# Second cross-attention: straight batches, early first keys and values, and projections in 128x32 pieces

## The chip, the cores and the metric

The kernel runs on one core of a Trainium2 chip. The metric is device microseconds of one launch; the median of three runs before the change is 1045.87 us (1045.58 to 1046.82). The names used below: PE is the matmul engine (TensorE), PEld its weight loads, DVE is VectorE, ACT ScalarE, POOL GpSimd, and SP issues the DMAs.

## The reference

The model is a two-layer perceiver in f32. Each layer is a cross-attention, a self-attention and a mixture of experts, each added to `x` (8 batches x 64 queries x 256) after a layer norm without weights. The change concerns the fourth of the six stages, the cross-attention of layer 1, over a context of 8 x 1601 x 256:

```python
def _L1_xattn_ref(x, context, Wq, Wk, Wv):      # 32 heads of 8
    q = x @ Wq.T
    k_raw = context @ Wk.T
    v_raw = context @ Wv.T
    q = q.reshape(b, n, NHEADS, HEAD_DIM).transpose(0, 2, 1, 3)
    kv = jnp.concatenate([k_raw, v_raw], axis=-1)
    kv = kv.reshape(b, m, NHEADS, HEAD_DIM, 2)
    k = kv[..., 0].transpose(0, 2, 1, 3)
    v = kv[..., 1].transpose(0, 2, 1, 3)
    q = _rmsnorm(q)                              # over the 8 values of a head
    k = _rmsnorm(k)
    scores = jnp.einsum('bhnd,bhmd->bhnm', q, k) * HEAD_DIM ** (-0.5)
    attn = jax.nn.softmax(scores, axis=-1)
    out = jnp.einsum('bhnm,bhmd->bhnd', attn, v)
    return out.transpose(0, 2, 1, 3).reshape(b, n, NHEADS * HEAD_DIM)
...
x = x + _L1_xattn_ref(_layernorm(x, axis=-1), ctx_2048, L1_xattn_Wq, L1_xattn_Wk, L1_xattn_Wv)
```

## The kernel before, in words

Each engine has its own program, written out by hand; semaphores join them. There is no scheduler: the order in the code is the order in which an engine takes its instructions.

The context of a batch is 13 tiles of 128 positions (`KT`, the last one with 65), and for the keys it is cut into `NCH` = 4 chunks of 4, 3, 3 and 3 tiles. SP loads a chunk at a time into `big`, which also holds the values `v1` and the queries `q1T` (DMA queue, L526).

The inner unit is the step `t` of `batch` (L921). In a step PE issues, one after the other: `scores` of tile t+1 (L887, eight matmuls of 32 rows of the array each, in four row groups); in the first two steps of a chunk `project_keys`, half (m = 0 or 1) of the keys of the chunk after next (L852, two matmuls 128x128 by 384 or 512 columns); `project_values` of tile t+4 (L871, two matmuls 128x128 by 256); in the third step of a chunk `mean_squares` (L862, four matmuls 128x32); and `mix` of tile t (L902, sixteen matmuls 128x32 by 128, in four column groups). Step 0 also turns and step 1 folds the result of the batch before (L911, L916). The fourth step of the first chunk has scores, values and mix alone. An f32 matmul stands as two records in the trace, each with its own weight load.

ACT computes exp of the scores (`exp`, L1235, two halves of 1024 columns), the squares of a chunk's keys (`square`, L1219), and in the third step of a chunk the reciprocal root for its heads as Ln and Exp in `r_heads` (`norm`, L1226 and L1228). SP then spreads the roots of 16 heads over the 128 partitions with four DMAs (`spread`, L539), and DVE multiplies keys and roots to `k1n` (`norm_k`, L1584). That stands in the second step of the chunk before, and behind it on DVE stand a copy of keys (`copy_k`, L1575) and one of values (`copy_v`, L1589). `scores` of a chunk's first tile waits for `k1_normed`, each `scores` for `p1_ready` (exp of the tile before).

Batches 0 to 5 run in a `Fori` loop of three turns with two batches each on PE, ACT, DVE and POOL; the last two batches are straight code. SP is straight throughout.

Ahead of the loop, after `layernorm(4)` (transposes L605, copies L1128 and L1437), PE projects the queries (L840), the keys of chunk 0 (L852), takes the mean squares of the queries (L953), then projects values, takes the mean squares of chunk 0 and 1, and so on. DVE copies the queries (L1628), ACT takes their roots (L1212, L1214), DVE scales them (L1635), and POOL builds the block form `q1bd` of a batch (`queries`, L1367).

The layer norm on DVE begins when the last expert of the stage before is added to `x` (L1774).

Of the kernel before, what the change touches and what calls it, by code (L numbers as in the profile page):

```python
# [22 lines left out]
ALU = mybir.AluOpType  # L23
# [8 lines left out]
P = 128  # L32
B, S, D = 8, 64, 256
T = B * S
# [96 lines left out]
def build(nc, a, out, stages=(1, 2, 3, 4, 5, 6)):  # L131
    with ExitStack() as ctx:
# [177 lines left out]
        q1_r = sem("q1_r")  # L310
        q1_normed = sem("q1_normed")
# [286 lines left out]
        def _(pe):  # L598
            def layernorm(stage):
# [6 lines left out]
                mm.then_inc(xn_turned, 1)  # L606
                pe.wait_ge(xnT_act, s + 1)
# [227 lines left out]

            def l1_xattn():
                pe.wait_ge(w1_loaded, 16)
# [5 lines left out]

                def project_keys(b, j, m):

                    w, n = chunk_width(j), b * NCH + j
                    if m == 0:
                        pe.wait_ge(ctxc_loaded[j], 16 * (b + 1))
                    if not (isinstance(n, int) and n == 0):
                        pe.wait_ge(r1_ln, n + 2)  # L850
# [3 lines left out]
                    mm.then_inc(k1_projected, 1)  # L854

                def mean_squares(b, j):
                    w = chunk_width(j) // 2
                    pe.wait_ge(k1_squared, b * NCH + j + 1)
                    for m in range(DC):
                        for k in range(2):  # L860
                            q = 32 * (2 * m + k)
                            mm = pe.matmul(bank[0][q:q + 32, 0:w], const("sum8"), sq1[:, m, k * w:(k + 1) * w],  # L862
                                           start=True, stop=True)
                    mm.then_inc(k1_meaned, 1)

                def project_values(b, t):
                    j = chunk_of(t)
                    if not (isinstance(b, int) and b * KT + t == 0):
                        pe.wait_ge(v1_copied, b * KT + t)
# [1010 lines left out]
```

## Time and profile before

| what | value |
|---|---|
| median of 3 runs | 1045.87 us (1045.58 to 1046.82) |
| profiled execution | 1045.91 us, span 1043.9 us |
| PE busy | 953.3 us, 91% of the span |
| PEld busy | 672.6 us, 64% |
| DVE, ACT busy | 426.4 us, 429.3 us (41% each) |
| POOL busy | 34.2 us, 3% |
| mean granted clock of PE | 0.951 |
| stage of the change | first scores at 437.20 us, last steps around 880 us |

The timeline gives for each merged piece its start in us from the start of the span, its length, engine, line, operation, output<-input, shapes and count, and in brackets the idle time of the engine ahead of it with what ended it. Matmuls overlap in the array, so a piece's length runs past the start of the next; what a group costs is the distance from its start to the next start, called a slot below. "<-issue" stands for idle time that nothing in the profile explains.

### The profile page before, as it was taken

What the parts mean: (1) busy time and instruction counts of PE and PEld (TensorE: products, weight loads), DVE (VectorE), ACT (ScalarE), POOL (GpSimd) and SP (SyncE); (2) the same over time, 40 slices, a digit from 0 to 9 for tenths busy, and PEclk for the clock granted to TensorE, in tenths of its full rate; (3) what the DMA queues carried; (4) which work ended last, traced back from release to release, by engine and by line L of the source; (5) the groups of instructions that cost most, each with busy time, mean ns of one, the idle gap of its engine ahead of it and who ended that gap; (6) DMA issues with size and microseconds to landing.
All of it is one profiled execution on the core that took longest, in us unless ns stands there. A gap on an engine that the chain in (4) does not pass through costs nothing.

```text
span 1043.9 us, 23332 instructions
## 1 busy us (share of the span) xinstructions
PE 953.3 (91%) x9088; PEld 672.6 (64%) x9088; DVE 426.4 (41%) x915; ACT 429.3 (41%) x745; POOL 34.2 (3%) x56
## 2 busy tenths in 40 slices
PE   3999997899999797799998999899999997669997
PEld 2899996667767554466665666566666665455654
DVE  4677668344445445232322232223223231444444
ACT  1566661223223111355554555465555555231210
POOL 0111110000000000000000000000000000300000
PEclk9999998899999898899998999999999999688999
DMA  3222222021130021313331333323233323000220
GB/s 106 52 57 57 57 59 87 1 81 40 40 100 26 0 76 65 56 32 68 67 65 42 61 72 62 73 37 69 61 67 68 68 31 99 1 2 31 75 75 35
DMA packets 57509, 57.95 MB, mean 56 GB/s; under 512 B 13149, under 2 KB 53597, under 8 KB 56285
## 3 DMA queue, kind: packets, MB, share of 16 engines
q1 hardware_dynamic: 57436, 56.87, 22.9%
q8 instruction: 60, 0.98, 0.4%
q14 instruction: 13, 0.10, 0.0%
HBM read 41.81 MB, written 0.52 MB: 41 GB/s over the span
## 4 chain that ended last, share of the span: by engine, by line
PE 88%; DVE 5%; ACT 3%; issue 2%; DMA 1%; SPq 0%; DVEq 0%; POOL 0%; ACTq 0%; POOLq 0%
PE banks L887 11%; PE banks L852 10%; PE banks L902 9%; PE banks L871 9%; PE banks L779 9%; PE banks L726 6%; PE banks L786 4%; PE banks L688 4%; PE banks L763 3%; PE banks L744 3%; PE banks L681 2%; PE banks L635 2%; PE banks L644 2%; PE banks L756 2%; PE banks L862 1%
## 5 line engine op out<-in xcount | busy, mean ns | idle before, releaser
L1235 ACT ACTIVATE wa<-banks 128x1024 f32<-128x1024 f32 x192 | 186.1, 1021 | 161.1 <-PE banks L887 161.1
L887 PE MATMUL banks<-q1bd,k1n 32*128 32x256 f32 (+1 forms) x1664 | 122.5, 409 | 14.3 <-issue 9.1
L871 PE MATMUL banks<-w,big 128*128 128x256 f32 x416 | 111.9, 392 | 0.5 <-DVE big L1589 0.5
L852 PE MATMUL banks<-big,w 128*128 128x384 f32 (+1 forms) x256 | 109.0, 551 | 0.4 <-ACT r_heads L1226 0.4
L902 PE MATMUL banks<-wa,big 128*32 128x128 f32 x3072 | 103.2, 275 | 0.0
L871 PEld LDWEIGHTS banks<-w,big 128*128 128x128 f32 x416 | 76.3, 191 | 40.3 <-issue 21.5
L887 PEld LDWEIGHTS banks<-q1bd,k1n 32*128 32x128 f32 (+1 forms) x1664 | 75.6, 185 | 38.5 <-issue 25.5
L902 PEld LDWEIGHTS banks<-wa,big 128*32 128x32 f32 x3072 | 80.4, 110 | 26.7 <-issue 24.4
L779 PE MATMUL banks<-xnT,wgu 128*128 128x512 f32 (+1 forms) x200 | 92.2, 615 | 0.0
L1589 DVE COPY big<-banks 128x256 f32<-128x256 f32 x104 | 44.1, 424 | 113.4 <-PE banks L871 113.3
L852 PEld LDWEIGHTS banks<-big,w 128*128 128x128 f32 x256 | 44.9, 195 | 44.6 <-issue 32.4
L779 PEld LDWEIGHTS banks<-xnT,wgu 128*128 128x128 f32 (+1 forms) x200 | 37.8, 190 | 46.6 <-issue 45.8
L726 PE MATMUL banks<-xnT,wa 128*128 128x512 f32 x128 | 59.3, 618 | 1.0 <-ACT xnT L1128 1.0
L1575 DVE COPY paT<-banks 128x512 f32<-128x512 f32 (+1 forms) x32 | 20.0, 625 | 72.9 <-PE banks L852 72.9
L688 PEld LDWEIGHTS banks<-v,probs0T 128*128 128x128 f32 x400 | 48.7, 192 | 1.4
L1182 ACT ACTIVATE kaT<-banks 128x512 f32<-128x512 f32 x16 | 9.6, 597 | 90.8 <-PE banks L726 90.8
L1774 DVE SCALAR_TENSOR_TENSOR x_sb<-banks,we,x_sb 128x256 f32<-128x256 f32 x100 | 41.5, 477 | 12.9 <-PE banks L786 11.3
L688 PE MATMUL banks<-v,probs0T 128*128 128x33 f32 x400 | 46.7, 272 | 0.0
L1575 DVE COPY pa<-banks 128x384 f32<-128x384 f32 x32 | 17.8, 556 | 70.0 <-PE banks L852 70.0
L726 PEld LDWEIGHTS banks<-xnT,wa 128*128 128x128 f32 x128 | 25.3, 199 | 30.5 <-issue 30.1
L605 PE MATMUL banks<-cst,xn 128*128 128x128 f32 x48 | 12.0, 426 | 31.8 <-DVE xn L1434 24.6
L1473 DVE TENSOR_REDUCE m_tile<-banks 128x8 f32<-128x1024 f32 x26 | 31.8, 1225 | 11.6 <-PE banks L663 11.6
(247 smaller groups left out, 1241.7 us busy)
## 6 DMA issues: line engine op xcount, KB each, us to landing
big<-in_ctxT SPq DMA_DIRECT2D x24, 384.0 KB, 4.1
qaT<-r_heads SPq DMA_DIRECT2D x96, 96.0 KB, 3.2
wa<-in_wa SPq DMA_DIRECT2D x8, 1024.0 KB, 4.8
wgu<-in_gu SPq DMA_DIRECT2D x17, 256.0 KB, 2.6
big<-in_ctxT SPq DMA_DIRECT2D x8, 512.0 KB, 4.8
qaT<-r_heads SPq DMA_DIRECT2D x32, 128.0 KB, 3.8
ctx_k<-in_ctxT SPq DMA_DIRECT2D x27, 128.0 KB, 2.0
ctx_v<-in_ctxT SPq DMA_DIRECT2D x26, 128.0 KB, 2.1
```

Of the source, the lines that this page charges most:

```text
L688: mm = pe.matmul(bank[3][:, g * w:(g + 1) * w], probs0T[:, g, :], v0[:, g, :], start=True, stop=True)
L726: mm = pe.matmul(bank[3 * u + j], w[:, o:o + HDA], xnT[:, c, :], start=(c == 0), stop=(c == DC - 1))
L779: mm = pe.matmul(bank[2 * (k % 2) + j][0:width, :], wgu[k][:, c, j, 0:width], xnT[:, c, :], start=(c == 0), stop=(c == DC - 1))
L786: mm = pe.matmul(bank[4 + 2 * (k % 2) + t // 2][:, (t % 2) * D:(t % 2 + 1) * D], hid[k][0:width, t * P:(t + 1) * P], wdn[k][0:width, :], s ...
L852: mm = pe.matmul(bank[m][:, 0:w], w1[:, 1, c, m * P:(m + 1) * P], ctxc[j][:, :, c, :], start=(c == 0), stop=(c == DC - 1))
L871: mm = pe.matmul(bank[2][:, 0:D], ctxc[j][:, t - CHUNK[j], c, :], w1[:, 2, c, :], start=(c == 0), stop=(c == DC - 1))
L887: mm = pe.matmul(bank[4 + q][0:keys, m * 256:(m + 1) * 256], k1n[j % 2][own, m, o:o + keys], q1bd[u][own, m, :, :].rearrange("p h q -> p ( ...
L902: mm = pe.matmul(bank[3][32 * q:32 * q + 32, s * P:(s + 1) * P], v1[0:keys, j % 2, t - CHUNK[j], g, :], p1_half(t, half)[0:keys, at:at + P ...
L1235: act.activation(p1_half(t, m)[0:keys, :], pair[2 + m][0:keys, :], ACT.Exp, scale=HD1 ** -0.5).then_inc(p1_ready, 1)
L1575: v.tensor_copy(k1f[j % 2][:, m, 0:w], bank[m][:, 0:w]).then_inc(k1_copied, 1)
L1589: v.tensor_copy(v1[:, j % 2, t - CHUNK[j], :, 0:2 * HD1], bank[2][:, 0:D].rearrange("p (g j) -> p g j", g=G1))\
L1774: ins = v.scalar_tensor_tensor(x[:, t, :], bank[4 + 2 * (k % 2) + t // 2][:, (t % 2) * D:(t % 2 + 1) * D], we[:, t, bass.ds(e, 1)], x[:, t ...
```

## The change

It has three parts. First, the loops over batches on PE, ACT, DVE and POOL become Python loops: all eight batches are straight code. Second, each 128x128 projection matmul of keys and of values becomes four matmuls of 128x32, one for each group of 32 output partitions. Third, the first keys and the first four values move ahead of `layernorm(4)` on PE (`l1_xattn_ahead`), into banks of their own; their copies move from DVE to ACT (`l1_xattn_keys`, `l1_xattn_values`); the mean squares of chunk 0 come right after the transposes of the layer norm; and the roots and the scaling of the queries are made in two parts, batch 0 first.

```diff
+            def project_keys(b, j, m):
...
+                for c in range(DC):
+                    for q in range(4):
+                        own = slice(q * QR, (q + 1) * QR)
+                        mm = pe.matmul(key_bank(n, m)[own, 0:w], w1[:, 1, c, m * P + q * QR:m * P + (q + 1) * QR],
+                                       ctxc[j][:, :, c, :], start=(c == 0), stop=(c == DC - 1), skip_group_check=True)
...
+            def project_values(b, t):
...
+                for c in range(DC):
+                    for q in range(4):
+                        own = slice(q * QR, (q + 1) * QR)
+                        mm = pe.matmul(value_bank(b, t)[own], ctxc[j][:, t - CHUNK[j], c, own], w1[:, 2, c, :],
+                                       start=(c == 0), stop=(c == DC - 1), skip_group_check=True)
...
+            def l1_xattn_ahead():
+                pe.wait_ge(w1_loaded, 16)
+                for m in range(DC):
+                    project_keys(0, 0, m)
+                pe.wait_ge(e_added, N1 + 1)
+                for t in range(4):
+                    project_values(0, t)
...
-                    for c in range(DC):
-                        mm = pe.matmul(bank[m][:, 0:w], w1[:, 1, c, m * P:(m + 1) * P], ctxc[j][:, :, c, :],
-                                       start=(c == 0), stop=(c == DC - 1))
...
-                    for c in range(DC):
-                        mm = pe.matmul(bank[2][:, 0:D], ctxc[j][:, t - CHUNK[j], c, :], w1[:, 2, c, :],
-                                       start=(c == 0), stop=(c == DC - 1))
...
                 for m in range(DC):
-                    project_keys(0, 0, m)
+                    project_keys(0, 1, m)
                 pe.wait_ge(q1_squared, 1)
...
-                with pe.Fori(0, B // 2 - 1) as i:
-                    for u in range(2):
-                        batch(i * 2 + u, u, True)
-                batch(B - 2, 0, True)
-                batch(B - 1, 1, False)
+                for b in range(B):
+                    batch(b, b % 2, b + 1 < B)
...
-                layernorm(4)
+                l1_xattn_ahead()
+                layernorm(4, lambda: mean_squares(0, 0))
...
+            def l1_xattn_keys():
+                w = chunk_width(0)
+                for m in range(DC):
+                    act.wait_ge(k1_projected, m + 1)
+                    act.activation(k1f[0][:, m, 0:w], bank[2 + m][:, 0:w], ACT.Copy).then_inc(k1_copied, 1)
...
+                norm(0, 0)
                 act.wait_ge(q1_projected, 1)
...
-                square(0, 0)
+                square(0, 1)
                 act.wait_ge(q1_meaned, 1)
-                mean_rsqrt(q1r, 6, T, 2).then_inc(q1_r, 1)
-                norm(0, 0)
-                square(0, 1)
+                act.activation(q1r[:], pair[3].rearrange("p (m q) -> p m q", m=DC), ACT.Ln, bias=eps[:, 1:2]).then_inc(q1_ln, 1)
+                act.wait_ge(q1_ln, 1)
+                act.activation(q1r[:, :, 0:S], q1r[:, :, 0:S], ACT.Exp, scale=-0.5).then_inc(q1_r, 1)
+                act.activation(q1r[:, :, S:], q1r[:, :, S:], ACT.Exp, scale=-0.5).then_inc(q1_r, 1)
                 norm(0, 1)
...
-                layernorm(4)
+                l1_xattn_keys()
+                layernorm(4, l1_xattn_values)
...
+                norm_k(0, 0)
                 v.wait_ge(q1_squared, 1)
```

PE, start of the stage, before: L605 are the transposes of the layer norm, L840 queries, L852 keys, L953 the queries' mean squares, L871 values, L862 mean squares of keys, L887 scores.

```order
L605 MATMUL banks<-cst,xn 128x128 x8
L840 MATMUL banks<-xnT,w 128x512 x4
L852 MATMUL banks<-big,w 128x512 x4
L953 MATMUL banks<-va,cst 128x512 x2
L871 MATMUL banks<-w,big 128x256 x2
L862 MATMUL banks<-kaT,cst 32x256 x4
L871 MATMUL banks<-w,big 128x256 x2
L852 MATMUL banks<-big,w 128x384 x4
L871 MATMUL banks<-w,big 128x256 x4
L862 MATMUL banks<-kaT,cst 32x192 x4
L887 MATMUL banks<-q1bd,k1n 128x256 x8
L965 UNCONDITIONAL_BRANCH
```

And after, where these are L606, L896, L859, L978, L880, L869 and L912:

```order
L859 MATMUL banks<-big,w 32x512 x16
L880 MATMUL banks<-w,big 32x256 x32
L606 MATMUL banks<-cst,xn 128x128 x8
L869 MATMUL banks<-kaT,cst 32x256 x4
L896 MATMUL banks<-xnT,w 128x512 x4
L859 MATMUL banks<-big,w 32x384 x16
L978 MATMUL banks<-va,cst 128x512 x2
L869 MATMUL banks<-kaT,cst 32x192 x4
L912 MATMUL banks<-q1bd,k1n 128x256 x16
```

The keys of chunk 0 and four tiles of values stand ahead of the transposes, their mean squares behind them, and no branch follows the first scores (the two groups of eight stand as sixteen).

PE, a chunk's second and third step in the settled batches, before (L902 is the mix):

```order
L852 MATMUL banks<-big,w 128x384 x2
L869 REGISTER_ALU
L871 MATMUL banks<-w,big 128x256 x2
L902 MATMUL banks<-wa,big 32x128 x16
L883 REGISTER_ALU
L887 MATMUL banks<-q1bd,k1n 128x256 x8
L869 REGISTER_ALU
L871 MATMUL banks<-w,big 128x256 x2
L862 MATMUL banks<-kaT,cst 32x192 x4
```

And after, where the mix is L927:

```order
L859 MATMUL banks<-big,w 32x384 x8
L880 MATMUL banks<-w,big 32x256 x8
L927 MATMUL banks<-wa,big 32x128 x16
L912 MATMUL banks<-q1bd,k1n 128x256 x8
L880 MATMUL banks<-w,big 32x256 x8
L869 MATMUL banks<-kaT,cst 32x192 x4
L927 MATMUL banks<-wa,big 32x128 x16
```

Keys and values are now eight matmuls of 32 output partitions where there were two of 128, and the register operations for the loop's counters are gone; the order of the groups is the same.

DVE, from the layer norm of the stage on, before (L1434 and L1437 are the norm, L1628 the copy of the queries, L1575 key copies, L1589 value copies, L1635 the scaling of the queries, L1584 `norm_k`):

```order
L1434 TENSOR_SCALAR xn<-x_sb,mv,rstd 128x256 x4
L1437 COPY xnT<-banks 128x512
L1628 COPY big<-banks 128x512 x2
L1575 COPY paT<-banks 128x512 x2
L1589 COPY big<-banks 128x16x16
L1635 TENSOR_TENSOR big<-big,zaT 128x1024
L1589 COPY big<-banks 128x16x16
L1575 COPY pa<-banks 128x384 x2
L1589 COPY big<-banks 128x16x16 x2
L1584 TENSOR_TENSOR k1n<-paT,qaT 128x1024
```

And after (L1459, L1462, L1609 `norm_k`, L1654 queries, L1600 key copies, L1661 scaling):

```order
L1459 TENSOR_SCALAR xn<-x_sb,mv,rstd 128x256 x4
L1462 COPY xnT<-banks 128x512
L1609 TENSOR_TENSOR k1n<-paT,qaT 128x1024
L1654 COPY big<-banks 128x512 x2
L1600 COPY pa<-banks 128x384 x2
L1661 TENSOR_TENSOR big<-big,zaT 128x2x64
L1661 TENSOR_TENSOR big<-big,zaT 128x2x448
```

`norm_k` of chunk 0 moved from the end of this row to a place ahead of the copies of the queries; the copies of the first keys and values left DVE.

## Rows read from the trace of the kernel before

**Rows 1.** The page: the chain that ended last, its shares of the span by engine

```profile
PE 88%; DVE 5%; ACT 3%; issue 2%; DMA 1%; SPq 0%; DVEq 0%; POOL 0%; ACTq 0%; POOLq 0%
```

**Rows 2.** Timeline, PE, batch starts: start us, us, what, [idle before <-releaser]

```profile
555.66 2.09 PE L887 MATMUL banks<-q1bd,k1n 32*128 32x256 f32 x16 [2.81 <-issue]
...
613.31 1.15 PE L887 MATMUL banks<-q1bd,k1n 32*128 32x256 f32 x16
...
671.16 2.09 PE L887 MATMUL banks<-q1bd,k1n 32*128 32x256 f32 x16 [3.13 <-issue]
...
782.03 1.15 PE L887 MATMUL banks<-q1bd,k1n 32*128 32x256 f32 x16
...
836.74 1.15 PE L887 MATMUL banks<-q1bd,k1n 32*128 32x256 f32 x16
```

**Rows 3.** Timeline, PE, settled stretch of the seventh batch

```profile
808.74 1.13 PE L871 MATMUL banks<-w,big 128*128 128x256 f32 x4
809.80 0.53 PE L862 MATMUL banks<-kaT,cst 128*32 128x192 f32 x8
810.15 1.06 PE L902 MATMUL banks<-wa,big 128*32 128x128 f32 x32
811.14 1.15 PE L887 MATMUL banks<-q1bd,k1n 32*128 32x256 f32 x16
812.21 1.98 PE L852 MATMUL banks<-big,w 128*128 128x512 f32 x4
814.03 1.03 PE L871 MATMUL banks<-w,big 128*128 128x256 f32 x4
814.99 1.08 PE L902 MATMUL banks<-wa,big 128*32 128x128 f32 x32
816.00 1.15 PE L887 MATMUL banks<-q1bd,k1n 32*128 32x256 f32 x16
```

**Rows 4.** Timeline, PE and ACT, the light step

```profile
795.56 1.15 PE L887 MATMUL banks<-q1bd,k1n 32*128 32x256 f32 x16
...
796.80 1.94 ACT L1235 ACTIVATE wa<-banks 128x1024 f32<-128x1024 f32 x2 [0.83 <-PE banks L887]
...
798.79 0.74 PEld L887 LDWEIGHTS banks<-q1bd,k1n 32*128 32x128 f32 x16 [0.28 <-ACT wa L1235]
```

**Rows 5.** Timelines, DVE and PE, first chunk's keys and the scores behind them

```profile
776.99 1.23 DVE L1584 TENSOR_TENSOR k1n<-paT,qaT 128x1024 f32<-128x1024 f32 x1 [3.29 <-DMA qaT<-r_heads]
...
778.56 1.15 PE L887 MATMUL banks<-q1bd,k1n 32*128 32x256 f32 x16
...
831.50 1.22 DVE L1584 TENSOR_TENSOR k1n<-paT,qaT 128x1024 f32<-128x1024 f32 x1 [3.09 <-DMA qaT<-r_heads]
...
833.27 1.15 PE L887 MATMUL banks<-q1bd,k1n 32*128 32x256 f32 x16
```

**Rows 6.** Timeline, all engines, start of the second cross-attention

```profile
413.89 0.60 ACT L1128 ACTIVATE xnT<-banks 128x512 f32<-128x512 f32 x1 [4.16 <-PE banks L605]
...
421.40 1.29 DVE L1628 COPY big<-banks 128x512 f32<-128x512 f32 x2 [6.82 <-ACT va L1255]
...
426.74 1.06 ACT L1214 ACTIVATE zaT<-zaT 128x1024 f32<-128x1024 f32 x1
...
428.19 0.42 ACT L1228 ACTIVATE r_heads<-r_heads 128x256 f32<-128x256 f32 x1
...
429.27 2.05 POOL L1367 TENSOR_TENSOR q1bd<-cst,big 128x512 f32<-128x512 f32 x2 [17.16 <-DVE big L1635]
...
429.87 0.56 DVE L1575 COPY pa<-banks 128x384 f32<-128x384 f32 x1 [0.41 <-PE banks L852]
...
431.75 0.84 ACT L1219 ACTIVATE kaT<-pa 128x768 f32<-128x768 f32 x1 [3.14 <-DVE pa L1575]
...
435.88 1.23 DVE L1584 TENSOR_TENSOR k1n<-paT,qaT 128x1024 f32<-128x1024 f32 x1 [1.78 <-DMA qaT<-r_heads]
...
437.20 2.09 PE L887 MATMUL banks<-q1bd,k1n 32*128 32x256 f32 x16 [3.11 <-issue]
```

More of the change, by code:

```diff
@@ new lines, in mean_squares @@
+            def mean_squares(b, j):
+                w = chunk_width(j) // 2
+                pe.wait_ge(k1_squared, b * NCH + j + 1)
+                for m in range(DC):
+                    for k in range(2):
+                        q = 32 * (2 * m + k)
+                        mm = pe.matmul(key_bank(b * NCH + j, 0)[q:q + 32, 0:w], const("sum8"), sq1[:, m, k * w:(k + 1) * w],
+                                       start=True, stop=True)
+                mm.then_inc(k1_meaned, 1)
+            def project_values(b, t):
+                j = chunk_of(t)
+                if not (isinstance(b, int) and b == 0 and t < 4):
+                    pe.wait_ge(v1_copied, b * KT + t)
+                for c in range(DC):
[3 more added lines that the diff above has]
+                                       start=(c == 0), stop=(c == DC - 1), skip_group_check=True)
+                mm.then_inc(v1_projected, 1)
@@ L842, in l1_xattn @@
                 mm.then_inc(q1_projected, 1)
[L844 to L850, printed above, removed]
-                    for c in range(DC):
-                        mm = pe.matmul(bank[m][:, 0:w], w1[:, 1, c, m * P:(m + 1) * P], ctxc[j][:, :, c, :],
-                                       start=(c == 0), stop=(c == DC - 1))
[L854 to L869, printed above, removed]
-                    for c in range(DC):
-                        mm = pe.matmul(bank[2][:, 0:D], ctxc[j][:, t - CHUNK[j], c, :], w1[:, 2, c, :],
-                                       start=(c == 0), stop=(c == DC - 1))
-                    mm.then_inc(v1_projected, 1)
                 def scores(b, t, u):
@@ L881, in scores @@
                         pe.wait_ge(q1bd_ready, b + 1)
[L882 removed]
+                    if b * KT + t > 0:
                         pe.wait_ge(p1_ready, (b * KT + t) * 2)
@@ new lines, in square, with norm @@
+            def square(b, j):
+                w = chunk_width(j)
+                act.wait_ge(k1_copied, (b * NCH + j + 1) * 2)
+                act.activation(sq1[:, :, 0:w], k1f[j % 2][:, :, 0:w], ACT.Square).then_inc(k1_squared, 1)
+            def norm(b, j):
+                n, w = b * NCH + j, chunk_width(j) // 2
+                act.wait_ge(k1_meaned, n + 1)
+                if not (isinstance(n, int) and n == 0):
+                    act.wait_ge(r1_spread, n * 64)
+                act.activation(r1_heads[:, 0:w], bank[2 if isinstance(n, int) and n == 0 else 0][:, 0:w], ACT.Ln, bias=eps[:, 1:2]).then_inc(r1_ln, 1)
+                act.wait_ge(r1_ln, n + 1)
+                act.activation(r1_heads[:, 0:w], r1_heads[:, 0:w], ACT.Exp, scale=-0.5).then_inc(r1_ready, 1)
@@ L1369, in queries @@
                         .then_inc(q1bd_ready, 1)
+                pool.wait_ge(q1_normed, 1)
                 queries(0, 0)
+                pool.wait_ge(q1_normed, 2)
                 queries(1, 1)
-                with pool.Fori(0, B // 2 - 1) as i:
-                    for u in range(2):
-                        pool.wait_ge(s1_scored, (i * 2 + u + 1) * 2 * KT + 2)
-                        queries(i * 2 + u + 2, u)
+                for b in range(2, B):
+                    pool.wait_ge(s1_scored, (b - 1) * 2 * KT + 2)
+                    queries(b, b % 2)
             def l1_attn():
@@ L1630, in l1_xattn @@
                 for m in range(DC):
[L1631 to L1632 removed]
+                    copy_k(0, 1, m)
                 v.wait_ge(q1_copied, 1)
[L1634 to L1648 removed]
+                for k, own in enumerate((slice(0, S), slice(S, T))):
+                    v.wait_ge(q1_r, k + 1)
+                    v.tensor_tensor(q1T[:, :, own], q1T[:, :, own], q1r[:, :, own], ALU.mult).then_inc(q1_normed, 1)
+                for b in range(B):
+                    batch(b, b + 1 < B)
                 norm_batch(B)
```

83 lines of the change are left out of this document (31 added, 52 removed).

## The prediction

> **What bounds the kernel now.** I read the page first. The chain that ended last lies 88% on PE (TensorE) [rows 1], so only time on PE, or time in which PE waits, can move the end. I went to the second cross-attention (441 to 885 us), where all edits sit, and read the timeline of PE there for one settled stretch [rows 3], then what stands at the ends of batches [rows 2], then the light step and who releases it [rows 4], then the DVE waits for spread reciprocal roots [rows 5], last the start of the stage on all engines [rows 6]. The reader should see this in them: inside a batch PE runs without a gap; two batch ends, and two only, have a gap in front of them that no engine explains ("issue"), followed by matmuls of double length; and the stage starts with a long serial chain in which PE mostly waits.
>
> **Part 1, the loop becomes straight code.** A settled batch lasts 836.74 - 782.03 = 54.71 us [rows 2]. The loop of three turns with two batches each has two back edges, at 555.66 and 671.16. The gaps there are 2.81 and 3.13 us, printed in the brackets of those rows. After each, PE's granted clock is at the lower of its two levels, as the first 16 score matmuls show with 2.09 us for 1.15 [rows 2]: PE had just stood still. The batch from 555.66 to 613.31 lasts 57.65, so it lost 2.94; the two from 671.16 to 782.03 last 110.87, so they lost 110.87 - 109.42 = 1.45. Together 2.81 + 3.13 + 2.94 + 1.45 = 10.3 us. The exit of the loop at 782.03 and the boundary at 836.74 are already straight and have neither gap nor long matmuls, so I take all 10.3 as removed. What could be late there instead is code supply for a longer program; see the rivals. **10.3.**
>
> **Part 2, keys and values in 128x32 pieces.** A column streamed by these matmuls, in the count of profile records (each f32 matmul is two), follows from rows 3. Write a slot as start to next start, c for the time of a column, e for what a 128x128 group pays when it comes straight after the scores (which use the array in 32-row tiles), x for what it pays when a 128x32 group follows. Values after scores: 809.80 - 808.74 = 1.06 = 4*256*c + e + x. Values after keys: 814.99 - 814.03 = 0.96 = 4*256*c + x. Keys of 512 after scores: 814.03 - 812.21 = 1.82 = 4*512*c + e. So e = 0.10, c = 0.84 ns, 4*256*c = 0.86, x = 0.10. The mix, which already consists of 128x32 pieces, streams 32 records of 128 columns, four side by side: 8*128*c = 0.86. Its slot is 1.01 after a 128x128 group (816.00 - 814.99) and 0.99 after the 128x32 mean squares (811.14 - 810.15) [rows 3]. So four pieces side by side cost as much streaming as one whole matmul, and for 128x32 work the entry costs about 0.02, not 0.10: there is only a quarter of the weights to load before the first columns can run.
>
> After the change keys, values, mean squares and mix all use the array alike, so in each step: keys 1.39 to 1.31 (e falls from 0.10 to 0.02), values 0.96 to 0.86 (x gone), mix 1.01 to 0.99. That is 0.20 us in a step with keys; a step of values and mean squares gains the same (1.06 to 0.88 and 0.02 at the mean squares). Scores, and the switches before and after them, stay.
>
> How many steps? 12 of the 13 in a batch. The thirteenth is the light one, with values and mix alone (the fourth of a chunk of four tiles): 798.79 - 795.56 = 3.23, and there exp on ACT, which starts 1.24 us after the scores and lasts 1.94, ends 0.05 before the next scores, whose weight load waited for it [rows 4]. ACT ends last, so nothing is gained. The next lightest step goes from 3.47 (1.07 + 1.06 + 0.35 + 0.99) to 3.27, still above 3.23. Seven batches x 12 x 0.20 = 16.8. In the last batch only five of the early steps count, since from its seventh step on the end hangs on exp and on a spread: 1.0. **17.8.**
>
> The wait that appears: DVE's norm_k for the first chunk of the next batch stands behind the spread DMAs. It ended at 776.99 + 1.23 = 778.22 with the scores at 778.56, and at 831.50 + 1.22 = 832.72 with the scores at 833.27 [rows 5]. These are the smallest and nearly the largest slack of seven such places: 0.34 and 0.55 us. From the moment that ACT releases the spread to these scores PE has three steps, each shorter by 0.20, so 0.60: the slack is used up and PE waits 0.05 to 0.26 us, about 0.9 us over seven. Behind norm_k on DVE stand a key copy and a value copy; PE needs the latter one slot after the scores, which covers it. **-0.9.** Bounds of part 2: if an entry by pieces costs what an entry by 128x128 costs (0.10), a step gains 0.12, so 10.7, and no DMA wait arises; above, nothing in the rows offers more than 0.20.
>
> **Part 3, early first keys and values.** Before, norm(0,0) came late: ACT's second r_heads operation ended 428.19 + 0.42 = 428.61, the spread landed and norm_k ran at 435.88 (7.27 later) and PE's scores(0,0) at 437.20 [rows 6]. Now keys(0,0) and the four first values run on PE while DVE and ACT still do the end of the FFN and the layer norm, and mean squares (0,0) right after the transposes. The copies on ACT delay the layer norm by some 0.4 us, bounded by one 512-wide copy (0.60), and PE, busy with the last values, is back at about that time. So norm(0,0) is queued on ACT behind the copy of xnT, 413.89 + 0.60 = 414.5 plus that, and its two operations (the second took 0.42, the first I put at the same) end at about 415.5. The chain from there, each from rows 6:
> - spread, 7.27: 422.8, then norm_k 1.23: 424.0.
> - DVE has the copies of q1T (1.29) and two key copies (0.56 each) behind norm_k: 426.5. The queries themselves are ready by about 420 and wait.
> - ACT: square(0,1) 0.84, Ln over 1024 columns 1.06, first Exp part about 0.3: 428.8.
> - DVE scales the first 64 queries, about 0.3; POOL builds q1bd, 2.05 / 2 = 1.03: scores(0,0) at 430.4.
> **437.2 - 430.4 = 6.8.** norm(0,1) is now behind the queries' Exp, its spread lands near 437.5, before its norm_k is due. Bounds: nothing (the chain through q1 costs as much as it did), and 9 if the spread, alone on its queue, takes 6 us.
>
> **Sum.** 10.3 + 17.8 - 0.9 + 6.8 = 34.0. The profiled execution took 1045.91 us around a span of 1043.9, against the median of 1045.87: 2.0 us lie outside of the span. 1043.9 - 34.0 + 2.0 = 1011.9.
>
> **The rivals.**
> - A, entry by pieces is as dear as before: a step gains 0.12 only. Speaks for it that the 0.02 is a difference of two slots near the grain of the rows. 84 + 5 steps x 0.08 = 7.1 back, 0.9 of wait saved: 1018.1. Chance 0.13.
> - B, the spread DMAs become the bound of each batch: they have been seen to vary, and every 0.1 us later is paid at seven places in full. With 1.4 us more at each, 9.8: 1021.7. Chance 0.08.
> - C, the back-edge time comes back as stalls for code at other places: 1022.2. Against it, the straight batches show none. Chance 0.07.
> - D, the start gains nothing, as DVE's order (norm_k, then the queries) holds the queries up: 1018.7. Chance 0.07.
> - E, slower: four pieces that stream the same columns do not run side by side as well as those of the mix. There are 64 key groups and 104 value groups with four rounds each, 672 rounds; the gain of 34.0 is gone from 51 ns for a round. Place: the slots of keys and values. The mix speaks against it: its 8 rounds of 107 ns streaming fill a slot of 1.01, switch included. If each round took 1.26 times its streaming, 256 rounds of 320 to 430 ns (mean 350) would cost 91 ns more and 416 of 215 ns 56 ns more, 23 + 23 = 46: 1011.9 + 46 = 1058. Chance 0.04.
>
> The Trainium skill (TensorE: Matmul & The Clock Gate, "Measured speedup vs the span model") gives 2.38 times for three column pieces with 512 columns, that is 1.26 times the streaming of one; this is where E's factor could come from, and by it the change would lose. The mix in this trace has 1.01 / 0.86 = 1.17 at most with the mode changes counted in, and its inner part agrees with the full factor of four; I side with the rows.
>
> **How the numbers follow.** The likeliest case has 0.61, at 1011.9, with 1009 to 1016 as its own range. The range that should hold 8 of 10 takes in A and D, most of the first, and the near half of B and C: 1007 to 1023. A difference of 0.2%, about 2 us, is what a measurement can tell from no change. All cases but E are faster by more: faster 0.95, the same 0.01, slower 0.04.
>
> **What the next profile would show.** Part 1: no "issue" gap of 3 us at a batch end, and a clock of 1.00 throughout from the second batch on. Part 2: slots of 1.31 for 384 columns of keys, 0.86 for values, 0.99 for the mix; batches of about 52.5 us (54.7 - 2.4 + 0.15); light step at 3.23; idle time of PE of 0.05 to 0.3 in front of the scores that open a batch, released by DVE's norm_k. Part 3: norm_k(0,0) near 422.8, scores(0,0) near 430.4. I am wrong if value slots stay at 0.96 or grow, if gaps without a releaser appear on PE at regular distances, or if scores(0,0) stay at 437.

## The result and the profile after

The changed kernel takes 1012.45 us (median of 4 runs, 1010.25 to 1013.47) against 1045.72 us before (4 runs, 1043.16 to 1046.82). The ratio is 0.9674 with a 95% interval of 0.9645 to 0.9704. The forecast was 1011.9 us, in a range of 1007 to 1023.

| what | before | after |
|---|---|---|
| profiled execution, its span | 1045.91, 1043.9 us | 1013.47, 1011.6 us |
| PE busy | 953.3 us, 91% | 926.7 us, 92% |
| stage (see below) | 484.43 us | 450.25 us |
| rest of the span behind the stage | 152.2 us | 154.0 us |

The page after, the chain by engine. Before it was 88% on PE [rows 1]:

```profile
PE 79%; ACT 6%; DVE 5%; DMA 4%; issue 2%; SPq 2%; POOL 0%; DVEq 0%; POOLq 0%; ACTq 0%
```

PE has lost share to ACT (3% before), DMA (1%) and the issuing of DMAs on SP (SPq, 0%); DVE has 5% in both. Waits that were hidden now end last in places. The timeline of PE after, a step with keys, the step with mean squares, and a step with 512 key columns, answers to [rows 3] (L912 scores, L859 keys, L880 values, L869 mean squares, L927 mix):

```profile
508.52 1.15 PE L912 MATMUL banks<-q1bd,k1n 32*128 32x256 f32 x16
509.60 1.50 PE L859 MATMUL banks<-big,w 128*32 128x384 f32 x16
510.91 1.05 PE L880 MATMUL banks<-w,big 128*32 128x256 f32 x16
511.77 1.06 PE L927 MATMUL banks<-wa,big 128*32 128x128 f32 x32
512.76 1.15 PE L912 MATMUL banks<-q1bd,k1n 32*128 32x256 f32 x16
513.84 1.07 PE L880 MATMUL banks<-w,big 128*32 128x256 f32 x16
514.72 0.51 PE L869 MATMUL banks<-kaT,cst 128*32 128x192 f32 x8
515.05 1.06 PE L927 MATMUL banks<-wa,big 128*32 128x128 f32 x32
516.03 1.15 PE L912 MATMUL banks<-q1bd,k1n 32*128 32x256 f32 x16
517.11 1.92 PE L859 MATMUL banks<-big,w 128*32 128x512 f32 x16
518.85 1.05 PE L880 MATMUL banks<-w,big 128*32 128x256 f32 x16
```

Start to start: keys of 384 columns 510.91 - 509.60 = 1.31, values behind them 0.86, mix 0.99, values behind scores 514.72 - 513.84 = 0.88, keys of 512 columns 1.74. The light step, which answers to [rows 4], and the place where a batch opens, which answers to [rows 5], in the same timeline:

```profile
501.06 1.15 PE L912 MATMUL banks<-q1bd,k1n 32*128 32x256 f32 x16
...
504.28 1.15 PE L912 MATMUL banks<-q1bd,k1n 32*128 32x256 f32 x16 [0.20 <-ACT wa L1260]
...
528.94 0.42 ACT L1238 ACTIVATE r_heads<-r_heads 128x256 f32<-128x256 f32 x1
...
536.19 1.06 PE L927 MATMUL banks<-wa,big 128*32 128x128 f32 x32
...
536.21 1.23 DVE L1609 TENSOR_TENSOR k1n<-paT,qaT 128x1024 f32<-128x1024 f32 x1 [3.53 <-DMA qaT<-r_heads]
537.49 1.15 PE L912 MATMUL banks<-q1bd,k1n 32*128 32x256 f32 x16 [0.24 <-DVE k1n L1609]
```

The light step takes 504.28 - 501.06 = 3.22 and waits for exp. At 537.49 PE waits for `norm_k`, which DVE could start only when the spread had landed. The mix ahead of the wait has a slot of 1.30 for 0.99, so the wait costs 0.3 us; the brackets show less than what is lost. PE's waits between 440 and 835 us, summed by releaser (us in total, times, longest):

```profile
PE banks L912 <- DVE k1n L1609: 1.9, 6, 0.4
PE banks L912 <- ACT wa L1260: 1.6, 8, 0.2
```

Seven batches open in this stretch. The seventh wait, of 0.14 us, is too short for this view.

The start of the stage, all engines, answers to [rows 6]:

```profile
414.47 0.42 ACT L1238 ACTIVATE r_heads<-r_heads 128x256 f32<-128x256 f32 x1
...
421.72 1.23 DVE L1609 TENSOR_TENSOR k1n<-paT,qaT 128x1024 f32<-128x1024 f32 x1 [7.66 <-DMA qaT<-r_heads]
422.86 1.28 DVE L1654 COPY big<-banks 128x512 f32<-128x512 f32 x2
424.06 1.01 DVE L1600 COPY pa<-banks 128x384 f32<-128x384 f32 x2
...
427.83 1.05 POOL L1391 TENSOR_TENSOR q1bd<-cst,big 128x512 f32<-128x512 f32 x1 [76.26 <-DVE big L1661]
...
429.03 2.09 PE L912 MATMUL banks<-q1bd,k1n 32*128 32x256 f32 x16 [2.50 <-POOL q1bd L1391]
```

### The profile page after: what moved, and what is told of

Read it like the earlier page. It is cut to its first block, busy times and chain, and to the rows that moved or that the text cites. A ratio compares the mean times of both kernels' runs of the same rounds, so it can differ in the third digit from the quotient of the medians.

```text
span 1011.6 us, 26788 instructions
## 1 busy us (share of the span) xinstructions
PE 926.7 (92%) x11104; PEld 636.3 (63%) x11104; DVE 424.0 (42%) x910; ACT 430.6 (43%) x749; POOL 34.2 (3%) x56
## 4 chain that ended last, share of the span: by engine, by line
PE 79%; ACT 6%; DVE 5%; DMA 4%; issue 2%; SPq 2%; POOL 0%; DVEq 0%; POOLq 0%; ACTq 0%
PE banks L912 10%; PE banks L782 9%; PE banks L859 8%; PE banks L880 6%; PE banks L927 6%; PE banks L729 6%; PE banks L789 4%; PE banks L691 4%; DMA qaT<-r_heads 4%; ACT wa L1260 3%; PE banks L766 3%; PE banks L747 3%; PE banks L684 3%; PE banks L638 2%; PE banks L647 2%
## 5 line engine op out<-in xcount | busy, mean ns | idle before, releaser
L912 PE MATMUL banks<-q1bd,k1n 32*128 32x256 f32 (+1 forms) x1664 | 120.6, 404 | 11.5 <-ACT wa L1260 6.0
L880 PE MATMUL banks<-w,big 128*32 128x256 f32 x1664 | 109.3, 381 | 0.0
L859 PE MATMUL banks<-big,w 128*32 128x384 f32 (+1 forms) x1024 | 103.4, 523 | 0.0
L927 PE MATMUL banks<-wa,big 128*32 128x128 f32 x3072 | 101.5, 273 | 0.0
L912 PEld LDWEIGHTS banks<-q1bd,k1n 32*128 32x128 f32 (+1 forms) x1664 | 74.9, 182 | 36.2 <-ACT wa L1260 14.1
L927 PEld LDWEIGHTS banks<-wa,big 128*32 128x32 f32 x3072 | 87.5, 110 | 15.3 <-issue 1.0
L880 PEld LDWEIGHTS banks<-w,big 128*32 128x32 f32 x1664 | 50.0, 110 | 58.7 <-issue 38.0
L859 PEld LDWEIGHTS banks<-big,w 128*32 128x32 f32 x1024 | 27.1, 110 | 51.2 <-issue 51.2
L1600 DVE COPY pa<-banks 128x384 f32<-128x384 f32 x32 | 17.7, 556 | 67.2 <-PE banks L859 67.2
L1600 DVE COPY paT<-banks 128x384 f32<-128x384 f32 (+1 forms) x30 | 18.6, 620 | 53.0 <-PE banks L859 52.7
L1179 ACT ACTIVATE probs0T<-banks 128x512 f32<-128x512 f32 x50 | 27.1, 595 | 20.3 <-PE banks L684 20.3
```

What stands on the lines that cost most here:

```text
L859: mm = pe.matmul(key_bank(n, m)[own, 0:w], w1[:, 1, c, m * P + q * QR:m * P + (q + 1) * QR], ctxc[j][:, :, c, :], start=(c == 0), stop=(c ...
L880: mm = pe.matmul(value_bank(b, t)[own], ctxc[j][:, t - CHUNK[j], c, own], w1[:, 2, c, :], start=(c == 0), stop=(c == DC - 1), skip_group_c ...
L912: mm = pe.matmul(bank[4 + q][0:keys, m * 256:(m + 1) * 256], k1n[j % 2][own, m, o:o + keys], q1bd[u][own, m, :, :].rearrange("p h q -> p ( ...
L927: mm = pe.matmul(bank[3][32 * q:32 * q + 32, s * P:(s + 1) * P], v1[0:keys, j % 2, t - CHUNK[j], g, :], p1_half(t, half)[0:keys, at:at + P ...
L1600: v.tensor_copy(k1f[j % 2][:, m, 0:w], bank[m][:, 0:w]).then_inc(k1_copied, 1)
```

## The experiments

Whole-kernel times scatter by some us for reasons outside the stage (last section), so I compare kernels by the stage itself. It is cut at four events of the profiled execution: the first DVE statistics of `layernorm(4)`, the first turn of a result (one per batch), the eighth turn, and the first DVE statistics of `layernorm(5)`. "Behind" is from there to the end of the span. Each kernel has one profiled execution, so the parts of the stage come without an interval; after and after_again, the same kernel twice, differ by 0.07 us in the stage.

| kernel | median us (runs) | start to first turn | seven batches | tail | stage | behind |
|---|---|---|---|---|---|---|
| before | 1045.72 (4) | 40.59 | 393.25 | 50.59 | 484.43 | 152.2 |
| after | 1012.45 (4) | 32.15 | 369.12 | 48.98 | 450.25 | 154.0 |
| straight_only | 1036.30 (8) | 39.90 | 383.05 | 50.01 | 472.96 | 159.9 |
| pieces_only | 1034.83 (4) | 39.46 | 382.05 | 49.32 | 470.83 | 158.2 |
| early_only | 1037.66 (10) | 32.16 | 393.69 | 50.55 | 476.40 | 152.0 |
| whole_both | 1023.45 (1) | 32.42 | 382.98 | 49.72 | 465.12 | 150.3 |
| whole_keys | 1019.86 (1) | 32.54 | 377.86 | 49.65 | 460.05 | 152.1 |
| whole_values | 1039.93 (7) | 32.51 | 390.65 | 50.52 | 473.68 | 158.2 |
| pieces_of_64 | 1020.35 (1) | 32.64 | 379.58 | 49.51 | 461.73 | 150.5 |
| spread_half_act | 1030.30 (4) | 32.23 | 387.52 | 51.39 | 471.14 | 150.5 |
| spread_half_pool | 1017.30 (4) | 32.07 | 370.28 | 49.60 | 451.95 | 159.9 |
| fold_late | 1013.40 (1) | 32.07 | 366.62 | 48.94 | 447.63 | 156.5 |
| after_again | 1011.34 (4) | 32.23 | 369.02 | 49.07 | 450.32 | 154.1 |
| packed | 1008.01 (4) | 42.71 | 364.86 | 38.07 | 445.64 | 152.1 |

(packed turns a result three steps later, so its three parts are cut at another point and only its stage compares.)

**Each part alone.** straight_only is the kernel before with nothing but this on PE, and the same on the other three engines:

```diff
-                with pe.Fori(0, B // 2 - 1) as i:
-                    for u in range(2):
-                        batch(i * 2 + u, u, True)
-                batch(B - 2, 0, True)
-                batch(B - 1, 1, False)
+                for b in range(B):
+                    batch(b, b % 2, b + 1 < B)
```

> The kernel before, with only the loops over batches turned into straight code on PE, ACT, DVE and POOL. My theory (the back edges cost gap and clock, 10.3 us, and straight code costs 0.05 in each of six light steps): about 10 us faster than before, 1035.7 us, and no gap of 3 us ahead of a batch. Rival (the time comes back as stalls for code elsewhere in the longer program): no faster than before, gaps without a releaser spread over the batches.

Measured: ratio 0.9916 (0.9894 to 0.9938), stage 11.47 us shorter. All seven batches last 54.71 to 54.77, and PE waits for nothing from the second batch to the eighth.

pieces_only is the kernel before with the pieces alone, loops kept:

```diff
-                        mm = pe.matmul(bank[2][:, 0:D], ctxc[j][:, t - CHUNK[j], c, :], w1[:, 2, c, :], ...
+                        for q in range(4):
+                            own = slice(q * QR, (q + 1) * QR)
+                            mm = pe.matmul(bank[2][own, 0:D], ctxc[j][:, t - CHUNK[j], c, own], w1[:, 2, c, :], ...
```

> The kernel before, with only keys and values projected in 128x32 pieces; loops and the order of the start stay. My theory (each of 89 steps saves one change of array mode and most of the entry after the scores, 0.20 us, less some 0.5 us of waits for the spread): 17 us faster than before, 1028.5 us, both back-edge gaps still there. Rival (entry by pieces as dear as by 128x128, so 0.12 a step): 1035. Rival (pieces do not run side by side when they stream the same columns): slower than before.

Measured: ratio 0.9876 (0.9834 to 0.9918), stage 13.60 us shorter. The timeline of PE, the two back edges:

```profile
549.68 2.09 PE L891 MATMUL banks<-q1bd,k1n 32*128 32x256 f32 x16 [4.08 <-issue]
...
662.04 2.09 PE L891 MATMUL banks<-q1bd,k1n 32*128 32x256 f32 x16 [3.81 <-issue]
```

The gaps have grown from 2.81 and 3.13 [rows 2] to 4.08 and 3.81, with a loop body of more matmuls. The stage gained less than the 17 us expected, and the median of 1034.83 us lies where the rival with 0.12 a step put it. The batches speak against that rival: one without a back edge went from 54.65 to 52.48 us, 2.17 less, where 0.12 a step gives 1.44. The whole time is near the rival's because the back edges got dearer, the batch openings wait for `norm_k` (0.11 to 1.28 us, 3.1 in sum), and the work behind the stage took 158.2 for 152.2 us.

early_only has the early first keys and values and the loops and 128x128 projections of before (the changed kernel with both other edits undone):

```diff
-                for b in range(B):
-                    batch(b, b % 2, b + 1 < B)
+                with pe.Fori(0, B // 2 - 1) as i:
...
-                    for q in range(4):
-                        own = slice(q * QR, (q + 1) * QR)
-                        mm = pe.matmul(value_bank(b, t)[own], ctxc[j][:, t - CHUNK[j], c, own], w1[:, 2, c, :], ...
+                    mm = pe.matmul(value_bank(b, t), ctxc[j][:, t - CHUNK[j], c, :], w1[:, 2, c, :], ...
```

> The kernel after, with 128x128 projections and with the loops of before: only the early first keys and values and the new order of the start are left. My theory (scores of the first tile start 8.2 us earlier, as in the changed kernel, and all behind them moves along): 1037.5 us. Rival (the start gains nothing that the end keeps): 1045.

Measured: ratio 0.9948 (0.9923 to 0.9973), stage 8.03 us shorter, 8.43 of it ahead of the first turn. The back edges are as before, with gaps of 2.98 and 3.08. The expectation was 8.2, against nothing by the rival.

**Whole projections in the changed kernel.** whole_both undoes the pieces and keeps the rest; whole_keys and whole_values undo one of the two:

```diff
-                    for q in range(4):
-                        own = slice(q * QR, (q + 1) * QR)
-                        mm = pe.matmul(key_bank(n, m)[own, 0:w], w1[:, 1, c, m * P + q * QR:m * P + (q + 1) * QR], ...
+                    mm = pe.matmul(key_bank(n, m)[:, 0:w], w1[:, 1, c, m * P:(m + 1) * P], ...
```

> The kernel after, with values again projected as 128x128, keys still in pieces. My theory (what is saved is changes of array mode): each step with keys now changes mode three times ahead of the mix and not once, and costs 0.32 us more than after, 0.12 more than before; the steps without keys are as before (0.20 more than after). With the wait for the spread gone again: 22 us slower than after, 1034.7 us. Rival (each piece is cheaper by itself, whatever stands beside it): only the values' own part comes back, 0.12 in 89 steps less 2.4 us of waits, 1021 us.

> The kernel after, with keys again projected as 128x128, values in pieces. My theory (changes of array mode): in a step with keys the change moves from between values and mix to between keys and values and nothing is saved there, so eight steps of a batch cost 0.20 more than after and the others the same; with the wait for the spread gone (0.4) a batch lasts 52.7 + 1.6 - 0.4 = 53.9 us. Rival (each piece is cheaper by itself): only the keys' own 0.08 comes back, 52.9 us.

> The changed kernel with keys and values both projected by 128x128 matmuls again, so the straight code and the early start without the pieces. Theory (parts add up): a batch takes the 54.71 us that a settled batch took before, the first turn comes at 440.0 to 440.8, the layer norm of the next stage some 14 us later than in the changed kernel, near 872, and the whole takes about 1027. Rival (pieces and straight code need each other): a batch longer than 54.71 by 0.3 us or more. The kernel with whole values took 55.81 and the one with whole keys 53.96 a batch; if the array's mode is what costs, both whole must come out below whole values alone, though more work is whole.

Measured: a batch takes 55.81 with whole values, 53.98 with whole keys, 54.71 with both whole and 52.73 with neither. All three fit the theory that changes of shape cost, and not its rivals. The stage with whole values is 23.4 us longer than after, where 22 was expected, and the rival had about 9. Whole values alone are dearer than both whole by 1.10 us a batch, though less of the work is whole. The timeline of PE in whole_values:

```profile
564.83 1.15 PE L910 MATMUL banks<-q1bd,k1n 32*128 32x256 f32 x16
565.90 1.50 PE L859 MATMUL banks<-big,w 128*32 128x384 f32 x16
567.33 1.13 PE L878 MATMUL banks<-w,big 128*128 128x256 f32 x4
568.39 1.08 PE L925 MATMUL banks<-wa,big 128*32 128x128 f32 x32
569.40 1.15 PE L910 MATMUL banks<-q1bd,k1n 32*128 32x256 f32 x16
```

The values, between two groups in 128x32, take 568.39 - 567.33 = 1.06 for 0.86, the keys ahead of them 1.43 for 1.31, and the mix 1.01 for 0.99: 0.34 for the change into a whole group and back. The timeline of PE in whole_keys has the way back alone:

```profile
563.83 1.56 PE L857 MATMUL banks<-big,w 128*128 128x384 f32 x4
565.32 1.07 PE L878 MATMUL banks<-w,big 128*32 128x256 f32 x16
566.20 1.06 PE L925 MATMUL banks<-wa,big 128*32 128x128 f32 x32
```

The whole keys take 1.49, which is 1.29 of streaming, 0.10 of entry behind the scores and 0.10 ahead of the pieces; the values behind them take 0.88 for 0.86. So leaving a whole group costs 0.12, and going from pieces into one costs the difference, 0.34 - 0.12 = 0.22. What costs is the change of shape between neighbours, and behind the scores the width of what follows.

**Pieces of 64 columns.** Two pieces of 64 in place of four of 32:

```diff
-                    for q in range(4):
-                        own = slice(q * QR, (q + 1) * QR)
+                    for q in range(2):
+                        own = slice(q * 64, (q + 1) * 64)
```

> The kernel after, with the projections in two pieces of 64 output partitions in place of four of 32. Theory 1 (what is saved behind the values is the change between two widths of tile, so 64 wide must change to the 32 wide mix as 128 wide does; the entry after the scores costs by the weights to load, half of 0.10): a step costs 0.15 more than after, a batch 54.1 us. Theory 2 (any tile narrower than the array is the same mode as the mix): a step costs 0.03 more, a batch 53.0 us or less.

Measured: 54.15 a batch in six of the seven, where theory 1 had 54.1 and theory 2 had 53.0 or less. The timeline of PE:

```profile
568.27 1.15 PE L912 MATMUL banks<-q1bd,k1n 32*128 32x256 f32 x16
569.35 1.08 PE L880 MATMUL banks<-w,big 128*64 128x256 f32 x8
570.36 0.53 PE L869 MATMUL banks<-kaT,cst 128*32 128x192 f32 x8
...
572.77 1.94 PE L859 MATMUL banks<-big,w 128*64 128x512 f32 x8
574.54 1.03 PE L880 MATMUL banks<-w,big 128*64 128x256 f32 x8
575.50 1.08 PE L927 MATMUL banks<-wa,big 128*32 128x128 f32 x32
576.52 1.15 PE L912 MATMUL banks<-q1bd,k1n 32*128 32x256 f32 x16
```

Keys of 512 columns behind scores take 1.74 in pieces of 32, 1.77 in pieces of 64 and 1.82 whole [rows 3]. Against 4 x 512 x 0.84 ns = 1.72 of streaming, the entry is 0.02, 0.05 and 0.10. Values ahead of a 128x32 mix take 0.96 in pieces of 64 as whole: for the array, 128x64 and 128x32 are different shapes, and the change costs the values' slot 0.10.

**The wait for the spread.** Two experiments tried to make the spread land earlier by issuing two of its four DMAs from another queue, first ACT's own, then POOL's:

```diff
-                        for k in range(2):
+                        for k in range(1):
...
+                    act.dma_start(r1[:, m, w:2 * w],
+                                  r1_heads[q:q + P // HD1, 0:w].unsqueeze(1).broadcast_to([P // HD1, HD1, w]))\
+                       .then_inc(r1_spread2, 16)
```

> The kernel after, with two of the four DMAs of a spread issued by ACT and the other two by SP, to land earlier. If the wait of 0.3 to 0.5 us ahead of a batch's first scores, the start and the tail hang on SP's four issues one after the other, then 2.5 us in the batches, 1.3 at the start and 0.9 at the tail are gained. Against it stand ACT's own issues (some 0.6 us each by SP's rows, if they occupy ACT as they do SP), which delay the exp behind the roots: hidden in steps with keys, paid once a batch ahead of the light step. I expect 1011 us, from 1008 to 1015. Rival (the spread is bound by the transfer, not by the issue): waits as before, 1012 to 1016.

> The kernel after, with two of the four DMAs of a spread issued by POOL, which is nearly idle, and two by SP. If issue on SP is the bound: no wait of PE ahead of a batch's first scores, start 1.3 and tail 0.9 us earlier, 1008 us. Rival (a DMA that POOL issues takes longer to land than the two issues it saves on SP, 1.3 us): the waits ahead of the batches grow, 1013 to 1025 us.

Measured, from ACT: 1030.3 us, seven batches 387.52, so 55.36 each. I had expected a gain; it is a loss of 2.6 us a batch. The timeline of ACT's queue, ACT and PE:

```profile
534.48 1.91 ACTq L1245 DMA_DIRECT2D qaT<-r_heads  x2
536.49 1.94 ACT L1269 ACTIVATE wa<-banks 128x1024 f32<-128x1024 f32 x2 [2.04 <-issue]
...
538.48 1.09 PE L913 MATMUL banks<-q1bd,k1n 32*65 32x256 f32 x16 [0.33 <-ACT wa L1269]
```

The two DMAs hold ACT for 1.91 us here (1.29 to 3.42 over the 32 pairs of the stage, mean 1.95), and the exp behind them starts 2.04 after the root where it was 0.63. PE pays for it; its waits for exp between 440 and 830 us, 1.6 in sum in the changed kernel, have become:

```profile
PE banks L913 <- ACT wa L1269: 18.0, 18, 2.3
```

The Trainium skill (DMA: Bandwidth & Descriptors, "SWDGE vs HWDGE vs iDMA") sends plain transfers to SP or ACT; this trace shows what ACT pays for that with exp waiting behind. Issued from POOL the stage takes 451.95 against 450.25, and the waits at batch openings are 0.17 to 0.90 in brackets. `norm_k` starts 7.48 us after the root's second operation on the mean of the seven openings, where it was 7.31: the DMAs issued from POOL land no earlier, as the rival said.

fold_late leaves the spread alone and puts work ahead of the wait. The fold of the last result moves from a batch's second step to its eleventh, which lies between the root's release and the opening scores (on DVE `place_batch`, which takes its result, moves along):

```diff
-                        if t == 1:
-                            pe.wait_ge(v1_copied, b * KT + 6)
+                        if t == 10:
+                            pe.wait_ge(v1_copied, min(b * KT + 15, B * KT))
```

> The changed kernel with the fold alone moved, from a batch's second step to its eleventh; the turn stays in the first step. Theory (the spread of the first chunk's roots ends last ahead of the scores that open a batch): the waits of 0.24 to 0.43 us released by norm_k there are gone, the wait of 0.20 us in the light step stays, and a batch takes about 52.3 us. Rival (these waits come from elsewhere, as the copies that stand behind them): they stay at 0.2 to 0.4 us and the batch at 52.7.

Measured: seven batches of 52.37 or 52.38 each, 0.36 us less than 52.73. PE's waits between 440 and 830 us in it:

```profile
PE banks L912 <- ACT wa L1260: 1.6, 8, 0.2
```

Those released by `norm_k` are gone and those of the light step stay. The timeline of fold_late where a batch opens:

```profile
534.96 1.22 DVE L1609 TENSOR_TENSOR k1n<-paT,qaT 128x1024 f32<-128x1024 f32 x1 [2.08 <-DMA qaT<-r_heads]
...
536.67 1.15 PE L912 MATMUL banks<-q1bd,k1n 32*128 32x256 f32 x16
```

`norm_k` ends at 536.18, now 0.49 ahead of the scores.

**Both idle places filled.** packed also moves the turn, from the first step to the light one (the fourth):

```diff
-                        if t == 0:
+                        if t == 3:
                             turn_batch(b)
```

> The changed kernel with two small jobs of PE moved inside a batch: the turn of the last result from a batch's first step to its light step (the fourth), where PE waited 0.20 us for exp anyway, and the fold from its second step to its eleventh, between the root's release and the scores that open the next batch. Nothing of the computation changes. Theory: the 0.3 to 0.5 us that PE waits ahead of batch-opening scores come from a spread that lands too late after a part of PE's work that has grown shorter; with the fold's 0.5 us or so inside that part the wait is gone, and the turn fills the light step. A batch of 52.73 us becomes about 52.1 (0.40 and 0.2 to 0.26 less), the tail after the last turn is shorter by 0.2 to 0.9, and the whole is some 4.5 us faster than the changed kernel in the same call. Rival: PE has no slack to fill, since the moved matmuls cost mode changes at their new places as at the old ones and the light step still hangs on ACT: a batch stays within 0.2 us of 52.73 and the whole within 1.5 us of the changed kernel.

> The changed kernel once more, so that packed can be compared with it on the same chip. Batches of 52.73 us and 1012.4 us; by the scatter seen so far of stages 5 and 6, whose work is the same in all kernels, one execution may lie up to 4 us off.

Measured: packed 1008.01 us (1007.41 to 1012.48) with a ratio to before of 0.9657 (0.9625 to 0.9688); the changed kernel again, 1011.34 us with 0.9689 (0.9643 to 0.9735). By the whole time packed is 3.3 us faster, where some 4.5 was expected, and the intervals overlap. The stage is clearer, though it is one execution each: 445.64 against 450.25 and 450.32, 4.6 shorter. Six of packed's seven batches take 52.10. PE of packed, the light step:

```profile
500.41 1.15 PE L912 MATMUL banks<-q1bd,k1n 32*128 32x256 f32 x16
501.49 1.07 PE L880 MATMUL banks<-w,big 128*32 128x256 f32 x16
502.37 1.06 PE L927 MATMUL banks<-wa,big 128*32 128x128 f32 x32
503.36 0.66 PE L936 MATMUL banks<-cst,zaT 128*128 128x128 f32 x4
503.94 1.15 PE L912 MATMUL banks<-q1bd,k1n 32*128 32x256 f32 x16
```

The turn takes 0.58 where 0.26 of waiting stood. packed is the fastest kernel of this study by the stage, and probably by the whole time.

## Why the prediction was right, and where it was not

The sum of 34.0 stands against 34.18 measured in the stage, but its three terms were off, by 1.2, -2.0 and 1.2, and cancelled. That the sum came out to 0.2 is luck.

| term | predicted | measured in the stage | from |
|---|---|---|---|
| straight code | 10.3 | 11.47 | before - straight_only |
| pieces, wait included | 16.9 | 14.87 | whole_both - after |
| early start | 6.8 | 8.03 | before - early_only |
| all | 34.0 | 34.18 | before - after |

The measured terms come from different pairs of kernels and add up to 34.37.

- **Straight code: right.** The seven batches gave 10.20, as counted from the back edges. The other 1.27 lies at the two ends, 0.69 ahead of the first turn and 0.58 in the tail, and most of it is the scatter of two spreads. Counted from the start of the root's second operation (L1228 before, L1238 after), the first `norm_k` started after 7.69 us in before and after 7.11 in straight_only; the other twelve traces have 7.03 to 7.28. In the tail PE waited 0.99 for the last chunk's `norm_k` in before and 0.41 in straight_only; this wait is 0.30 to 1.32 over all traces, with and without loops. No gap without a releaser came back elsewhere, so rival C is out.
- **Pieces: right.** e = 0.10 for whole groups, 0.02 for pieces, x = 0.10 and the forecast slots of 1.31, 0.86 and 0.99 all came out to 0.01. Of the 2.0 us that the term lacks, 1.6 are the wait below. fold_late, where nothing waits for the spread, shows the steps' gain undisturbed: 54.71 - 52.37 = 2.34 a batch for twelve steps, 0.195 each where 0.20 was said. Rival A (0.12 a step) would have left 53.3.
- **The wait for the spread: found at the right place, mis-sized.** The term was 0.9 us over seven; 7 x 0.36 = 2.5 is what fold_late gets back. This is the mechanism of rival B, at about a quarter of the 1.4 us an opening that B put on it. The step that failed is the slack, 0.34 to 0.55, taken from two places of before. Counted from the start of the root's second operation, the opening scores came 8.88 later in before (8.83 in straight code), and `norm_k` started after 7.06 to 7.31, mean 7.18, and took 1.27 with its hand-over to PE: a slack of 0.43. With three steps of 0.20 less, PE is ready after 8.24. In after `norm_k` started after 7.17 to 7.46, mean 7.31, and 7.31 + 1.27 - 8.24 = 0.34 of waiting, on the mean of the seven places. The forecast had 0.13; missing were the 0.05 between looped and straight code, the hand-over of 0.04 and 0.13 of the spread itself. The spread scatters in all kernels: at the openings `norm_k` starts after 6.97 to 8.29 in the twelve traces in which SP alone issues it, with means of 7.17 to 7.45, and before stands at the low end of them. Where the slack is used up, a late spread is paid in full and an early one gives nothing back.
- **Early start: right in its order, 1.2 too small.** The durations that the prediction lists from 422.8 on add up to 7.17 us, to scores at 430.0; its 430.4 holds 0.4 that it doesn't name (measured from `norm_k` to the scores: 7.31). The root's two operations ended at 414.89 for "about 415.5"; the spread, alone on its queue, took 6.83 for 7.27; the two key copies 1.01 for 1.12. `norm_k` came at 421.72 for 422.8 and the scores at 429.03 for 430.4, 8.2 us earlier than in [rows 6]. Some 0.4 to 0.6 of the gain is again the slow first spread of before, which the prediction had carried over as the 7.27. Rival D is out.
- **Rival E: wrong.** Sixteen records of 384 columns, four side by side, fill a slot of 1.31, which is 4 x 384 x 0.84 ns = 1.29 and the entry. The four pieces share the array without loss. The Trainium skill (TensorE: Matmul & The Clock Gate, "Measured speedup vs the span model") has 2.38 times for three pieces; by this trace four pieces get the full factor of four, and the measurement decides.
- **What the sum left out:** the stages behind took 154.0 for 152.2 us with the same instructions, 1.8 back. The span came out at 1011.6 where 1043.9 - 34.0 = 1009.9 was forecast, and this is why; the median lies 1.0 below the profiled execution. The last section has the reason as far as the rows show it.
- The clock of 1.00 "from the second batch on" held through the seven batches and most of the tail: the granted clock is 1.00 from 492 to 853 us, 0.75 in the 2 us behind it, and 0.50 from 855 to the end of the stage.

Are the three parts independent? 11.47 + 13.60 + 8.03 = 33.1 against 34.2. The pieces gain 13.60 in the looped kernel and 14.87 in the straight one. In the seven batches the difference is larger, 13.86 - 11.20 = 2.66: the gaps of the back edges are 1.95 longer than before, and the waits for `norm_k` are 3.1 in sum in pieces_only and 2.0 in after. The two ends give 1.39 back: ahead of the first turn the pieces gain 1.13 in the looped kernel and 0.27 beside the early start, in the tail 1.27 and 0.74.

## What to carry to other kernels

Order and shape the matmuls of an inner loop so that neighbours use the array in the same tile shape: here the change from a whole group to pieces cost 0.12 us and the change back 0.22, and making one of several groups uniform can be worse than none (55.81 for 54.71 a batch). Shortening the bound engine spends slack elsewhere: work out PE's time between release and need, compare it with the mean and the scatter of the chain beside it, and if it falls short, move work that can go anywhere into that stretch; packed got 4.6 us of stage so. Check a prediction by its terms as well, since a right sum can hide three wrong sizes.

## What was not expected of the hardware

The work behind the stage is the same in all kernels, yet it took 150.3 to 159.9 us. The first 44 to 54 us of it are `layernorm(5)` and the stage up to the next layer norm, where PE has thin work. The table by stretch (us, PE busy with its instructions, PEld, DVE, ACT, POOL, the granted clock, DMA share, GB/s) for whole_both, before, after and straight_only:

```profile
871.30:915.80 44.50, 29.84 (x352) 22.65 (x352) 19.98 (x44) 16.31 (x41) 7.83 (x16) 0.82 0.01 1
```

```profile
891.80:937.90 46.10, 31.51 (x352) 23.93 (x352) 19.92 (x44) 16.32 (x41) 7.85 (x16) 0.77 0.01 1
```

```profile
857.60:905.50 47.90, 33.43 (x352) 25.25 (x352) 19.98 (x44) 16.21 (x41) 7.82 (x16) 0.71 0.00 1
```

```profile
880.70:934.90 54.20, 40.04 (x352) 30.14 (x352) 19.98 (x45) 16.31 (x41) 7.83 (x16) 0.56 0.00 1
```

The same 352 matmuls, with DVE and ACT busy as long, take 44.5 us at a mean granted clock of 0.82 and 54.2 us at 0.56. Behind this stretch all fourteen traces need 105.5 to 106.3 us. So up to 10 us go with the clock in a stretch that no edit touched, about as much as one part of this change is worth. The single executions of straight_only lie in two groups, 1034.2 to 1036.7 and 1042.5 to 1042.7, and those of early_only at 1036.5 to 1038.1 and 1043.0 to 1045.8. That these groups come from the same cause was not tested. Nor do the runs tell why one execution gets the low clock for longer than another with the same work ahead of it.

The second surprise is the price of a DMA on an engine that computes: 1.95 us of ACT's queue for two, on the mean of 32 pairs.
